# The division of a recurrence's output by its root mean square moves from VectorE to GpSimd in seven of eight blocks

**Profile.** The page is one execution under the profiler, slowest core; times in us unless marked ns, Lnnn a source line. Parts: engine busy times, 40 slices in busy tenths (PEclk is TensorE's granted clock), DMA queues, the critical chain, the costliest instruction groups (busy, mean ns, idle before and its releaser), DMA issues.

```text
span 3053.5 us, 26638 instructions
## 1 busy us (share of the span) xinstructions
PE 1426.0 (47%) x7334; PEld 784.3 (26%) x7334; DVE 2915.4 (95%) x4511; ACT 1028.6 (34%) x2541; POOL 1118.9 (37%) x1262
## 2 busy tenths in 40 slices
PE   3979999990000399799988990000003220010001
PEld 1434444440000255455555550000002210000000
DVE  7199999999999999999999999999999999999995
ACT  4445555520000266466655664234430000000000
POOL 5141112200588411511133118998878640020002
PEclk9999999995555699899999995555555565555555
DMA  7459433230344443234332334334543560020001
GB/s 185 159 172 284 139 100 97 92 119 25 95 139 129 147 151 107 92 101 168 111 101 94 112 133 91 58 69 97 124 95 102 164 198 0 12 70 0 0 0 55
DMA packets 305597, 319.68 MB, mean 105 GB/s; under 512 B 33908, under 2 KB 282520, under 8 KB 301224
## 3 DMA queue, kind: packets, MB, share of 16 engines
q1 hardware_dynamic: 280872, 284.35, 30.0%
q0 software_dynamic: 24576, 33.64, 5.4%
HBM read 179.26 MB, written 138.63 MB: 104 GB/s over the span
## 4 chain that ended last, share of the span: by engine, by line
DVE 95%; PE 2%; DMA 1%; issue 1%; POOL 0%; SPq 0%; ACT 0%; POOLq 0%; DVEq 0%
DVE work L1363 11%; DVE work L1349 10%; DVE d_ps L1354 10%; DVE delta L1368 10%; DVE work L1377 10%; DVE work L1382 9%; DVE d_ps L1372 5%; DVE wu L1317 2%; DVE work L1313 2%; DVE work L1358 2%; DVE work L1421 2%; DVE work L1420 2%; DVE work L1288 2%; DVE work L1225 1%; DVE wu L1248 1%; DVE wu L1254 1%
## 5 line engine op out<-in xcount | busy, mean ns | idle before, releaser
L692 PE MATMUL y_ps<-wo_sb,og 128*128 128x256 f32 x128 | 46.9, 503 | 1123.9 <-POOL og L1077 1118.3
L1363 DVE TENSOR_TENSOR work<-work 128x512 f32<-128x512 f32 x512 | 366.5, 716 | 0.6
L1349 DVE TENSOR_TENSOR work<-d_ps,wu 128x512 f32<-128x512 f32 x512 | 351.4, 686 | 0.3
L1354 DVE TENSOR_REDUCE d_ps<-work 128x32 f32<-128x512 f32 x512 | 351.2, 686 | 0.3
L1368 DVE TENSOR_REDUCE delta<-work 128x128 f32<-128x512 f32 x512 | 346.0, 676 | 0.0
L692 PEld LDWEIGHTS y_ps<-wo_sb,og 128*128 128x128 f32 x128 | 31.5, 258 | 1134.8 <-POOL og L1077 657.0
L1377 DVE TENSOR_TENSOR work<-d_ps,qg 128x1024 f32<-128x1024 f32 x256 | 311.8, 1218 | 0.0
L669 PE MATMUL y_ps<-wp,passing 128*128 128x256 f32 x1248 | 311.0, 392 | 0.6 <-ACT passing L830 0.6
L1382 DVE TENSOR_REDUCE work<-work 128x64 f32<-128x1024 f32 x256 | 309.5, 1209 | 0.3
L1026 POOL TENSOR_SCALAR svar<-ssq 128x1 f32<-128x1 f32 x156 | 79.4, 509 | 588.8 <-ACT junk L813 587.6
L1077 POOL TENSOR_TENSOR og<-og,wp 128x1024 f32<-128x1024 f32 x16 | 48.5, 3048 | 586.4 <-DMA wp<-o_scratch 586.4
(11 more groups left out here) (233 smaller groups left out, 3636.8 us busy)
## 6 DMA issues: line engine op xcount, KB each, us to landing
qkv_scratch<-passing SPq DMA_DIRECT2D x96, 256.0 KB, 2.5
kqv<-qkv_scratch SPq DMA_DIRECT2D x24, 1024.0 KB, 9.2
xs_scratch<-rowpair SPq DMA_DIRECT2D x39, 514.0 KB, 4.6
xT<-xs_scratch SPq DMA_DIRECT2D x39, 514.0 KB, 5.0
wp<-w_scratch SPq DMA_DIRECT2D x39, 512.0 KB
wp<-in_w SPq DMA_DIRECT2D x39, 512.0 KB
ys_scratch<-y_sb SPq DMA_DIRECT2D x78, 256.0 KB, 2.6
x_in<-in_x SPq DMA_DIRECT2D x128, 128.0 KB, 2.5
```

The source lines that it names most:

```text
L1349: at_w[h] = step(V.tensor_tensor(pw[h], bc_mid(st[h], CH), wu[:, n, :, 0:DH].rearrange("p (o c) i -> p o c i", o=1).broadcast_to(CJI), ALU ...
L1354: at_v[h] = step(V.tensor_reduce(vh[h], pw[h], AX, ALU.add))
L1363: at_o[h] = step(V.tensor_tensor(po[h], kg[:, n, :, :].rearrange("p (o i) c -> p o i c", o=1).broadcast_to(JIC), bc_mid(uj[:, n, h * HJ:(h ...
```

**Starting point.**

- median of 3 runs: 3057.57 us (3057.01 to 3065.64)
- the profiled execution: 3055.24 us, span 3053.5 us
- VectorE (DVE) busy: 2915.4 us, 95%
- TensorE (PE) busy: 1426.0 us, 47%
- GpSimd (POOL) busy: 1118.9 us, 37%
- ScalarE (ACT) busy: 1028.6 us, 34%

**Task.**

```python
def step(S, inp):                      # over T = 1024 tokens, for 8 x 16 heads
    qt, kt, vt, at, bt = inp
    err = vt - jnp.einsum('bij,bi->bj', S, kt)
    S = at[:, None, None] * S + bt[:, None, None] * (kt[:, :, None] * err[:, None, :])
    return (S, jnp.einsum('bij,bi->bj', S, qt))
_, O = lax.scan(step, S0, ...)
O = O * lax.rsqrt(jnp.mean(O * O, -1, keepdims=True) + EPS) * rms_w[None, :, None, :]
...
x = x + ((O * g) @ Wo) * silu(ffn(xn))
```

**Modification.** For blocks 0 to 6 `finish` ends once the raw output is complete (`o_raw`). GpSimd squares, sums, does Newton's method and multiplies, with a wait on its own semaphore `o_part` after each operation. It reads `oj`, squares into `o_out` and writes the result there. VectorE waits for `o_ready` of the last block before `pm` overwrites the tile. GpSimd's calls stand at seven fixed places in its program. Block 7 stays on VectorE.

```diff
+        rms = sb("rms", [P, 3, TB])
...
+            def part_of(ins):
+                ins.then_inc(s["o_part"], 1)
+                parts[0] += 1
+                pool.wait_ge(s["o_part"], parts[0])
+
+            def out_norm(tau):
+
+                pool.wait_ge(s["o_raw"], tau + 1)
+                if tau > 0:
+                    pool.wait_ge(s["o_out"], tau * 16)
+                raw = oj.rearrange("p n j c -> p j n c")
+                dst = o_out[:, :, :].rearrange("p j (n c) -> p j n c", c=CH)
+                part_of(G.tensor_tensor(dst, raw, raw, ALU.mult))
+                r = DH
+                while r > 1:
+                    r //= 2
+                    o_ = rms[:, 0:1, :] if r == 1 else o_out[:, 0:r, :]
+                    part_of(G.tensor_tensor(o_, o_out[:, 0:r, :], o_out[:, r:2 * r, :], ALU.add))
+                part_of(G.tensor_scalar(rms[:, 0, :], rms[:, 0, :], 1.0 / DH, RMS_EPS, ALU.mult, ALU.add))
+                x_, r_, q_ = (rms[:, i, :] for i in range(3))
+                part_of(G.tensor_scalar(r_.bitcast(I32), x_.bitcast(I32), -0.5, MAGIC, ALU.mult, ALU.add))
+                for _ in range(3):
+                    part_of(G.tensor_tensor(q_, r_, r_, ALU.mult))
+                    part_of(G.tensor_tensor(q_, q_, x_, ALU.mult))
+                    part_of(G.tensor_scalar(q_, q_, -0.5, 1.5, ALU.mult, ALU.add))
+                    part_of(G.tensor_tensor(r_, r_, q_, ALU.mult))
+                scale = rms[:, 1, :].rearrange("p (o n c) -> p o n c", o=1, c=CH).broadcast_to([P, DH, NCH, CH])
+                G.tensor_tensor(dst, raw, scale, ALU.mult).then_inc(s["o_ready"], 1)
+
             for tau in range(NB):
...
+                if tau == 6:
+                    out_norm(0)
...
             for g in range(NG):
...
+                if g == 24:
+                    out_norm(1)
...
             for q in range(4 * TILES):
...
+                if q == 39:
+                    out_norm(2)
+                if q == 109:
+                    out_norm(3)
...
             for i in range(NG + 1):
...
+                if i == 14:
+                    out_norm(4)
+            out_norm(5)
 
             for n in range(NG):
...
+                if n == 6 * B:
+                    out_norm(6)
...
                     k5 = pre(V.tensor_tensor(pa[:, :, :, at:at + CH - gap], kc[:, :, :, gap:CH], kc[:, :, :, 0:CH - gap], ALU.mult))
                     at += CH - gap
+                if tau > 0:
+                    dve.wait_ge(s["o_ready"], tau)
                 at = 0
                 for gap in range(CH):
                     k6 = pre(V.tensor_tensor(pm[:, :, :, at:at + CH - gap], qc[:, :, :, gap:CH], kc[:, :, :, 0:CH - gap], ALU.mult))
...
                     pre_done(pre(V.tensor_tensor(oj[:, :, :, gap:CH], oj[:, :, :, gap:CH], part, ALU.add)))
                     at += w_
+                if tau + 1 < NB:
+                    V.tensor_copy(delta[:, 0:1], delta[:, 0:1]).then_inc(s["o_raw"], 1)
+                    dve.wait_ge(s["o_raw"], tau + 1)
+                    return
                 sq = tmp[:, 0:DH * TB].rearrange("p (n j c) -> p n j c", n=NCH, j=DH)
```

More of the change, by code:

```diff
@@ L231, in bass_delta_moe @@
         u_full u_free gd_ready stage_out0 stage_out1 stage_out2 stage_out3
-        heads_in heads_free prepared chain o_ready o_out
+        heads_in heads_free prepared chain o_raw o_part o_ready o_out
         gmax gexp dgate sel_ready pre_full ddisp pos_ready et_ready
@@ L985, in tables @@
                 G.memset(nsq[:, 0, 1:2], 0.0).then_inc(s["tables_done"], 1)
+            parts = [0]
+            def part_of(ins):
[24 more added lines that the diff above has]
+                G.tensor_tensor(dst, raw, scale, ALU.mult).then_inc(s["o_ready"], 1)
             for tau in range(NB):
```

**Effect.** The edit cost 3.3% of the run time.

The changed kernel takes 3158.14 us (median of 4 runs, 3155.04 to 3168.86) against 3059.09 us (4 runs, 3057.01 to 3065.64): a ratio of 1.0326, interval 1.0295 to 1.0357. The profiled execution has a span of 3153.3 us, 99.8 us more than before.

The account below looks back on a forecast made before the run. VectorE, busy 2915.4 of 3053.5 us, was taken to set the time. Six blocks losing 8 us and the first 30 us give 78 us, plus 7 us for later lateness: 3142 us, range 3095 to 3188 us.

Parts of the forecast that it names:

- What leaves VectorE, 11.2 us a block: On VectorE, the stretch from the square to the end of the last product is removed seven times: 79 us, all on the path.
- Block 0, 30 us lost: After block 0, VectorE gets the tile at about 554 instead of 524.6 us, as GpSimd passes its last halo copy at 533.32 us.
- GpSimd needs 20 us for a division: The twenty operations of one normalization on GpSimd, scaled from its product times, were estimated at 20 us.
- GpSimd's 20 us come nearly whole out of VectorE's preparation: a net loss of about 8 us a block: In the next block's preparation the two engines take turns, losing about 8 us net in each of six blocks.
- may reach a later normalization after VectorE needs it: I add 7 us: GpSimd's scatter and expert work, delayed by its waiting, may make it late at later blocks; 7 us added.

**Why the direction was right and the total came near by luck.**

The prediction was 3142 us (3095 to 3188); 3158.14 us were measured. The main cause of the 3.3% is that GpSimd reaches the division late at four of seven blocks, since the call stands behind its other work: VectorE stood 146.7 us before the product that overwrites the raw output. With six of the seven calls moved ahead in GpSimd's program (block 1's was on time already), and nothing left out, that wait was zero and the kernel took 3044.2 us, 0.9954 of before.

**What leaves VectorE, 11.2 us a block: right.** With GpSimd's arithmetic left out, block 1, at which GpSimd was on time, took 24.9 us from the completed raw output to the product that overwrites it, where it had taken 35.7 us in the kernel before: 10.8 us less.

**Block 0, 30 us lost, since GpSimd comes to it only behind its halo copies: right.** Before the change the last of these copies stood 46 us after the raw output; in the changed kernel GpSimd began the division 49.6 us after it, and 32.1 us were lost. With this one call moved up, block 0 took 37.3 us instead of 69.6 us and the kernel took 3124.85 us.

**GpSimd needs 20 us for a division: right.** 19.9 us in block 0, with VectorE standing; beside a VectorE at work, in block 1, it took 31.9 us.

**"GpSimd's 20 us come nearly whole out of VectorE's preparation: a net loss of about 8 us a block": this step failed.** The forecast was that the two engines take turns. They do get in each other's way, but where GpSimd is on time sharing costs 12.4 us (37.3 us with GpSimd's arithmetic, 24.9 us without it, in block 1). Against 10.8 us saved that is a net loss of 1.6 us; with the calls moved up, blocks 1 to 4 took 37.3 us each. Where GpSimd is late its 20 us do come whole out of VectorE, but because VectorE stands and waits, and the earlier call ends that. The timeline of both engines in block 1 of the changed kernel shows how it divides:

```profile
919.86 7.83 POOL L1002 TENSOR_TENSOR o_out<-work 128x2048 f32<-128x2048 f32 x1 [15.81 <-DVE delta L1472]
924.26 10.52 DVE L1300 TENSOR_TENSOR wu<-wu 128x2048 f32<-128x2048 f32 x3
927.76 7.60 POOL L1007 TENSOR_TENSOR o_out<-o_out 128x1024 f32<-128x1024 f32 x3
...
937.33 0.52 POOL L1013 TENSOR_TENSOR rms<-rms 128x128 f32<-128x128 f32 x1
937.57 0.56 DVE L1279 SCALAR_TENSOR_TENSOR rinv<-nsq,rinv 128x256 f32<-128x256 f32 x1
...
941.76 4.67 DVE L1305 TENSOR_TENSOR kqv<-kqv,rinv 128x4096 f32<-128x4096 f32 x1
942.24 4.35 POOL L1014 TENSOR_SCALAR rms<-rms 128x128 f32<-128x128 f32 x1
...
947.26 4.53 POOL L1017 TENSOR_TENSOR o_out<-work,rms 128x2048 f32<-128x2048 f32 x1
947.39 4.50 DVE L1314 TENSOR_TENSOR fm<-decay 128x64 f32<-128x64 f32 x1
```

Beside large operations the engines stop each other: VectorE's three additions take 10.52 us instead of 4.28 us, and its product of 64 elements, issued 0.13 us behind GpSimd's last product, 4.50 us instead of 0.23 us. But Newton's small steps of both engines fit between each other: 0.56 us where VectorE needs 0.42 us alone. Not every microsecond of GpSimd's arithmetic falls on VectorE: 12.4 of 19.9 us were lost. The Trainium skill, "SBUF — State Buffer", section "Who interferes with whom", says that a VectorE instruction with two inputs in SBUF contends with a GpSimd instruction that reads SBUF, that the contention on the shared pair of ports is an exclusive lock, and that the order of issue decides who blocks. The large rows agree: 0.23 us became 4.50 us beside one of 4.53 us that had begun first.

**GpSimd, delayed by its own waiting, "may reach a later normalization after VectorE needs it: I add 7 us": mis-sized.** Blocks 2, 3 and 4 lost 22.3, 22.1 and 24.4 us, 69 us in all. Named as a possibility, the late arrival was the largest part of the result, and I had priced it as a remainder. Six blocks at 8 us, 48 us in all, were forecast for sharing, and the three blocks at which GpSimd was on time gained 6 us together, up to the start of the next recurrence; the late arrivals after block 0 were priced 62 us too low. These two errors nearly cancel, and the range held by that luck, not by the mechanism.

**Why it repeats.** Between the calls for blocks 2 and 3 GpSimd has 70 steps of the expert stage to serve. The kernel before showed their pace already: GpSimd came to the two steps behind which these calls were put at 1224.86 and 1590.99 us, 366.1 us apart, and VectorE's raw outputs of the two blocks were complete at 1229.18 and 1572.83 us, 343.7 us apart.

```profile
1224.86 0.82 POOL L1026 TENSOR_SCALAR svar<-ssq 128x1 f32<-128x1 f32 x1
...
1590.99 0.82 POOL L1026 TENSOR_SCALAR svar<-ssq 128x1 f32<-128x1 f32 x1
```

So GpSimd was 4 us early at the place of block 2's call and 18 us late at that of block 3's before anything was added. In the changed kernel it comes to the first of these steps 77.4 us later, at 1302.23 us, while the raw output of block 2 comes only 35.7 us later: ahead of that step now stand the divisions of blocks 0 and 1, 19.9 and 47.7 us of GpSimd's time, 15.8 us of it waiting for VectorE. It starts the divisions of blocks 2 and 3 at 1303.02 and 1668.71 us, 365.7 us apart; VectorE's raw outputs of these blocks are now 366.0 us apart. VectorE had the shorter round and was held to GpSimd's. So lateness isn't used up by waiting once. With GpSimd's arithmetic left out the kernel still waited 77.8 us and took 3052.79 us, hardly less than before; and with the tile overwritten some 40 us later in the preparation, VectorE ran ahead, found GpSimd up to 94.0 us late, and the kernel still took 3113.47 us. In the order that left no wait, 61 steps stand between the two calls instead of 70.

**What the gain of the mended order is.** With all calls on time the kernel is some 12 us faster than before (3044.2 against 3056.5 us), and this isn't the division's doing: from raw output to the end of the next block's preparation, blocks 1 to 3 took 81.5 us against 79.9 us before. Blocks 4 and 5 gained, 81.6 against 94.1 us and 88.3 against 101.3 us. In the timelines GpSimd stands there in the division, where before its final norm of the expert layer and its output products ran beside the preparation. That these collisions were the price is read from the timelines and not shown by a run: which of the moved calls brings the gain was not tried alone.

**What to carry to other kernels.**

Work given to an engine that runs its program in order starts when that program reaches it: before costing the arithmetic, line up, block by block, the time at which the engine comes by with the time at which the data is there and the time at which its place is wanted. Wait on the engine that has slack: with the same arithmetic the kernel was 3.3% slower with VectorE waiting and 0.5% faster with GpSimd waiting. Check also whether the helper's round between two calls is shorter than the round of the engine it serves (365.7 against 343.7 us here); if it is not, a later deadline gives back only a part, 45 us of 99 here, and the wait comes again at the next call.

**What the runs showed of the hardware that I had not expected.**

Sharing between VectorE and GpSimd is far from one price: GpSimd's `tensor_scalar` of 128 elements, 0.30 us alone, lasted 4.35 us beside a VectorE product of 4.67 us, while chains of small steps on both engines hardly slowed (0.52 against 0.46 us on GpSimd).

A GpSimd product of a tile with itself, 128x2048, took 3.60 us (4.19 us after block 4) and one of two different tiles 4.46 to 4.50 us, with VectorE standing by. The Trainium skill, "GPSIMD Engine Reference", section "3.1 Elementwise — side-by-side cycle accounting", gives 4497 ns for an addition of this size and 2293 ns on VectorE; the product of two tiles agrees (VectorE's took 2.29 us), and the square is faster than that.
